# A graph attention stage: exponentials in PSUM, masks on two engines, and the weighted sum with rows as output

## The chip, the cores and the metric

The kernel runs on one core of one Trainium2 chip. Its engines are TensorE (matmuls), VectorE, ScalarE (activations) and GpSimd (which also issues casting DMAs); SyncE issues the other DMAs. The metric is the device time of one execution in microseconds. Before the change the median of three runs is 1001.5 us (1000.11 to 1001.86).

## The reference

x is 4096 nodes of 128 features, adj a 4096 x 4096 matrix of zeros and ones (float32). Four graph layers follow each other, each with a residual and a layer norm. The change touches the first one only:

```python
conv = einsum('nd,hdf->hnf', x, kernels)            # 2 heads, 64 features each
a_self, a_neigh = ...                               # one number for each node and head
scores = elu(a_self[:, :, None] + a_neigh[:, None, :])
mask = exp(adj * NEG_BIG) * NEG_BIG                 # no edge: -1e10
p = softmax(scores + mask)
out = einsum('hnm,hmf->hnf', p, conv)
x = layernorm(x + out)
```

The next layers are products of adj with the nodes (in 8-bit adj, read back by DMA), with the same residual and norm.

## The kernel before

The attention is a loop of 128 **units**, in two blocks of 2048 target nodes (columns). A unit is one block, one head and one tile of 128 neighbours (partitions): a 128 x 2048 tile of weights p, transposed. Six **segments** (half a head, a whole, half, twice) each accumulate in four PSUM banks, 4 to 7; at a segment's end the sums are copied out.

With exp(self) of all targets in a row (ea_row) and the neighbour's numbers as scale and bias by partition, a weight is min(max(ea_row, floor), exp(...)) times the mask. Per unit n:

- **ScalarE** (L662, L659) takes the exponential of the 2048 columns into a two-deep ring in SBUF (ering). For the first 1024 columns of even units and 512 of odd ones the mask goes into the exponent: ScalarE writes ea_row into PSUM (L646, the seed), TensorE adds -2^100 where the complement of the mask is one (L452), and ScalarE reads it back through the exponential (L659). The complement of a mask is made on ScalarE too (L629, comp), once for two units and one load ahead.
- **VectorE** (L908) makes the max/min of all 2048 columns from ea_row and ering into a four-deep ring (xring), and multiplies the columns that were not masked in the exponent by the mask in place (L918).
- **TensorE** (L465) takes convx, 128 neighbours x 65 (64 features and a one), as the stationary operand and the 2048 weights as four moving pieces of 512. The result is 65 x 2048, feature by target. At a segment's end ScalarE copies it to SBUF (L676, oT), TensorE transposes it (L478), and ScalarE copies the transposes to att or att_part (L687).
- **GpSimd** issues the casts (L373): each turns 2048 x 512 of adj to 8 bit in DRAM, in two DMAs. There are sixteen, k = 0 to 15. SyncE then loads a mask with a transposing DMA (L296) into one of four slots (mring); one mask serves four units of a head. Cast 1 waits for mask 0, cast 2 for mask 1, cast 3 for mask 2; the others wait for units (CAST_AT).

The order of all of this is written out by hand in the loops of each engine; semaphores count units. Between units VectorE and ScalarE put in the division by the sum of weights (finish, L971 on), the norm of finished groups of 8 tiles (norm_step, L936), and their halves in 16 bit. After unit 127 the last two groups go through division and norm (L1024 to L1032), while TensorE has begun the next layer (members, L495), which needs the groups (parts1_ready) for its last quarters.

Of the kernel before, what the change touches and what calls it, by code (L numbers as in the profile page):

```python
# [21 lines left out]
def build(nc, x, adj, att_w, att_v, w2, w3, w3_self, out):  # L22
# [33 lines left out]
    BIG = float(2 ** 100)  # L56
    ONES8 = 0x3838
# [7 lines left out]
    BACK_AT, TAKE_AT, FINISH_AT, SCALE_AT = 2, 6, 10, 9  # L65
# [13 lines left out]
    with ctx:  # L79
# [12 lines left out]
        ering = sb("ering", [P, EB, BW])  # L92
        mring = sb("mring", [P, MS, LOAD, BW], bf16)
        comp = sb("comp", [P, CB, PW], int16)
        oT = sb("oT", [FX, BW])
# [24 lines left out]
        mask_bits = mring[:].bitcast(int16)  # L120
        mask_j = mring[:].rearrange("p s t n -> p (s t n)").bitcast(fp8).rearrange(
            "p (s t n j) -> p s t n j", s=MS, t=LOAD, j=2)
        comp_j = comp[:].rearrange("p c n -> p (c n)").bitcast(fp8).rearrange("p (c n j) -> p c n j", c=CB, j=2)
# [3 lines left out]
        sq_junk = ering[:].rearrange("p a (b n) -> p (a b) n", n=GW)  # L127
# [23 lines left out]
        ident_big = sb("ident_big", [P, P], bf16)  # L151
# [45 lines left out]
        comp_made = sem("comp_made")  # L197
        mask_made = sem("mask_made")
        primed = sem("primed")
        seeded = sem("seeded")  # L200
# [6 lines left out]
        back_made = sem("back_made")  # L207
        back_taken = sem("back_taken")
# [50 lines left out]
        def part_of(n):  # L259

            return 0 if n < PLAIN else PART[n % 2]
# [11 lines left out]
        COMP_FIRST = PLAIN // 2  # L273
# [7 lines left out]
        def _(sp):  # L281
# [18 lines left out]
            def load_row(b, h, nth, free):  # L300

                if free:
                    sp.wait_ge(raw_made, free)
# [61 lines left out]
        def _(pool):  # L365
# [18 lines left out]
        def _(pe):  # L384
# [16 lines left out]
            def self_terms(half):  # L401

                pe.wait_ge(xT_copied, NG if half else 2)
                for q in range(2):
                    r = 2 * half + q
                    last = nc.tensor.matmul(ps[:, 6 * (1 - half) + q, :], v_wide,
# [28 lines left out]
            def mask(n):  # L435

                part = part_of(n)
                if not part:
                    return
# [743 lines left out]
```

## Time and profile before

| | |
|---|---|
| median of 3 runs | 1001.5 us |
| profiled execution | 1002.3 us, span 1000.3 us |
| mean granted clock of TensorE | 0.959 |
| TensorE busy | 894.0 us (89%) |
| VectorE busy | 657.9 us (66%) |
| ScalarE busy | 574.4 us (57%) |
| GpSimd busy | 28.0 us (3%) |

The busy time of a group of instructions is its count times the mean duration; a TensorE row overlaps the next one, as its end is modelled, so the pace of TensorE is read from the distance of starts. A float32 matmul appears as two passes (rows). "PEld" is the load of the stationary operand, which runs beside the matmul before. An entry in brackets behind a row is the idle time ahead of it and the instruction that ended it. A slice is a fortieth of the span, 25 us.

### The profile page before, as it was taken

Reading aid. Unit: us, or ns where it says so; the run is one execution under the profiler, and the core shown is the slowest. Engines: PE = TensorE matmul, PEld = TensorE weight load, DVE = VectorE, ACT = ScalarE, POOL = GpSimd, SP = SyncE. Lnnn points to the kernel's source line nnn. Section 1 sums busy time; section 2 is a strip of 40 time slices with the busy share of each in tenths; the row PEclk is TensorE's granted clock in tenths of the full one; section 3 lists DMA queues with packets and bytes.
Section 4 is the critical chain, followed back from the end, with each engine's and each line's share of the span. In section 5 each row is a group of like instructions: output and inputs, shape, how many; then the busy total and the mean of one; then the engine's idle time right before and its main releaser. Section 6 shows DMA issues by size and latency. Waiting matters only on the chain.

```text
span 1000.3 us, 10746 instructions
## 1 busy us (share of the span) xinstructions
PE 894.0 (89%) x3792; PEld 421.1 (42%) x3792; DVE 657.9 (66%) x1054; ACT 574.4 (57%) x708; POOL 28.0 (3%) x36
## 2 busy tenths in 40 slices
PE   7446799999999998999999998999999999999950
PEld 5112233333333332333333367888555554555530
DVE  4836699999999999999999954545333232101038
ACT  2425799999999998999999632221213223010123
POOL 0000010010000100000000000000000000000000
PEclk9777899999999999999999999999999999999985
DMA  8879599989832997238000013566648474746302
GB/s 136 83 85 126 62 77 85 117 84 73 92 84 47 126 67 56 50 77 211 1 0 0 1 53 90 131 161 168 140 113 162 92 168 90 162 112 141 84 1 84
DMA packets 269643, 92.29 MB, mean 92 GB/s; under 512 B 198880, under 2 KB 269216, under 8 KB 269216
## 3 DMA queue, kind: packets, MB, share of 16 engines
q1 hardware_dynamic: 235904, 74.75, 33.9%
q0 software_dynamic: 33280, 16.78, 23.6%
q8 instruction: 26, 0.43, 0.2%
q10 hardware_dynamic: 416, 0.20, 0.1%
q14 instruction: 17, 0.14, 0.0%
HBM read 89.59 MB, written 18.91 MB: 108 GB/s over the span
## 4 chain that ended last, share of the span: by engine, by line
PE 69%; ACT 11%; DMA 10%; DVE 6%; issue 4%; POOL 0%; DVEq 0%; ACTq 0%; POOLq 0%
PE ps L465 30%; PE ps L552 22%; PE ps L495 10%; DMA adj<-in_adj 7%; ACT ering L662 4%; PE ps L452 3%; ACT ering L659 3%; DMA mring<-adj 3%; DVE xring L908 1%; PE ps L573 1%; PE ps L574 1%; ACT comp L629 1%; ACT xn L701 1%; ACT oT L676 1%; DVE xring L1144 1%
## 5 line engine op out<-in xcount | busy, mean ns | idle before, releaser
L465 PE MATMUL ps<-xring,convx 128*65 128x512 f32 x1024 | 468.6, 602 | 15.9 <-DVE xring L918 11.7
L908 DVE SCALAR_TENSOR_TENSOR xring<-ea_row,floor_r,ering 128x2048 f32<-128x2048 f32 x128 | 300.4, 2347 | 49.7 <-ACT ering L662 38.8
L465 PEld LDWEIGHTS ps<-xring,convx 128*65 128x65 f32 x1024 | 141.5, 140 | 282.5 <-issue 251.3
L918 DVE TENSOR_TENSOR xring<-xring,mring 128x1024 f32<-128x1024 f32 (+2 forms) x128 | 194.6, 1521 | 0.0
L662 ACT ACTIVATE ering<-ea_row,e_bias,sc 128x1024 f32<-128x1024 f32 (+2 forms) x128 | 188.5, 1474 | 0.8 <-DVE xring L908 0.7
L659 ACT ACTIVATE ering<-ps,e_bias,sc 128x1024 f32<-128x1024 f32 x122 | 120.0, 984 | 16.4 <-PE ps L452 9.9
L779 ACT ACTIVATE xring<-ps 128x512 f32<-128x512 f32 x16 | 9.6, 597 | 195.7 <-PE ps L552 195.7
L495 PE MATMUL ps<-parts_a,stream 128*128 128x257 f16 x1024 | 116.1, 276 | 4.7 <-DVE parts_a L963 4.7
L552 PE MATMUL ps<-stream,ea_row 128*128 128x512 fp8e4 x512 | 113.0, 380 | 0.0
L552 PE MATMUL ps<-stream,parts_a 128*128 128x512 fp8e4 x512 | 113.0, 380 | 0.0
L495 PEld LDWEIGHTS ps<-parts_a,stream 128*128 128x128 fp8e4 x1024 | 100.7, 99 | 19.6 <-issue 5.8
L646 ACT ACTIVATE ps<-ea_row 128x1024 f32<-128x1024 f32 x122 | 99.4, 814 | 4.2
L629 ACT ACTIVATE comp<-mring 128x1024 int16<-128x1024 int16 x61 | 63.7, 1044 | 44.1 <-DMA mring<-adj 44.1
L452 PE MATMUL ps<-comp,ident_big 128*128 128x512 fp8e4 x183 | 60.7, 387 | 25.5 <-ACT ps L646 25.5
L701 ACT ACTIVATE xn<-xn,shift_n,rstd 128x128 f32<-128x128 f32 (+1 forms) x96 | 39.6, 483 | 76.0 <-DVE shift_n L956 76.0
L1070 DVE TENSOR_SCALAR convx<-ps 128x512 f32 (+1 forms) x8 | 5.5, 692 | 110.5 <-PE ps L574 110.5
L552 PEld LDWEIGHTS ps<-stream,parts_a 128*128 128x128 f16 x512 | 50.2, 98 | 57.0
L552 PEld LDWEIGHTS ps<-stream,ea_row 128*128 128x128 f16 x512 | 50.1, 98 | 57.1
L963 DVE SCALAR_TENSOR_TENSOR parts_a<-xn,parts_a (+2 forms) x12 | 10.5, 872 | 72.7 <-ACT parts_a L708 72.7
L452 PEld LDWEIGHTS ps<-comp,ident_big 128*128 128x128 bf16 x183 | 17.6, 98 | 82.7 <-issue 79.9
L373 POOL DMA_DIRECT2D adj<-in_adj x32 | 27.8, 872 | 354.2 <-DVE xring L918 279.6
L573 PE MATMUL ps<-xring 128*128 128x128 f32 x128 | 25.0, 277 | 1.5 <-ACT xring L782 1.5
(121 smaller groups left out, 404.0 us busy)
## 6 DMA issues: line engine op xcount, KB each, us to landing
adj<-in_adj POOLq DMA_DIRECT2D x32, 512.0 KB, 17.3
stream<-adj SPq DMA_DIRECT2D x7, 2048.0 KB, 9.2
ea_row<-a_rows SPq DMA_DIRECT2D x3, 1024.0 KB, 5.3
xn<-in_x SPq DMA_DIRECT2D x4, 512.0 KB, 9.5
stream<-adj SPq DMA_DIRECT2D x2, 1024.0 KB, 5.6
out<-xn SPq DMA_DIRECT2D x8, 256.0 KB, 2.1
mring<-adj SPq DMA_TRANSPOSE x16, 6.0
stream<-adj SPq DMA_TRANSPOSE x16, 9.7
```

Source lines behind the costliest of these rows:

```text
L452: last = nc.tensor.matmul(ps[:, bank + i, :], ident_big[:], comp_j[:, (n // 2) % CB, cols, n % 2], start=False, stop=True, skip_group_chec ...
L465: last = nc.tensor.matmul(ps[0:FX, 4 + r, :], convx[:, u, h, :], xring[:, n % XB, r * GW:(r + 1) * GW], start=n in STARTS, stop=n + 1 in S ...
L495: last = nc.tensor.matmul(ps[:, 4 * slot + e, 0:2 * D + 1], stream[:, slot, t, first:first + 2 * P - 1:2], parts_a[:, t, :], start=t == 0, ...
L552: last = nc.tensor.matmul(ps[:, slot, :], parts[:, t, half * D:(half + 1) * D], stream_j[:, slot, t // 2, :, t % 2], start=t == 0 and half ...
L573: nc.tensor.matmul(ps[:, 4 + slot, cols], xT[:, slot, cols], w[:, 0, :], start=True, stop=False)
L629: nc.scalar.activation(comp[:, c % CB, :], mask_bits[:, load_of(n) % MS, unit(n)[2] // 2 % LOAD, 0:PW], ACT.Copy, scale=-1.0, bias=float(O ...
L646: nc.scalar.activation(ps[:, bank:bank + part // GW, :].rearrange("p b n -> p (b n)"), ea_row[:, unit(n)[1], 0:part], ACT.Copy).then_inc(s ...
L659: nc.scalar.activation(ering[:, n % EB, 0:part], ps[:, bank:bank + part // GW, :].rearrange("p b n -> p (b n)"), ACT.Exp, bias=e_bias[:, h ...
L662: nc.scalar.activation(ering[:, n % EB, part:BW], ea_row[:, h, part:BW], ACT.Exp, bias=e_bias[:, h, u:u + 1], scale=sc[:, h, u:u + 1]).the ...
L701: last = nc.scalar.activation(node, node, ACT.Identity, scale=rstd[:, at + i:at + i + 1], bias=shift_n[:, at + i:at + i + 1])
L908: nc.vector.scalar_tensor_tensor(out=xring[:, n % XB, :], in0=ea_row[:, h, :], scalar=floor_r[:, h, u:u + 1], in1=ering[:, n % EB, :], op0 ...
L918: nc.vector.tensor_tensor(rest, rest, mask_j[:, load_of(n) % MS, u // 2 % LOAD, part:BW, n % 2], ALU.mult).then_inc(p_made, 1)
```

## The change

1. **Exponentials go to PSUM.** The 2048 columns of a unit are two pieces of 1024, each with its own two banks (0 and 1, 2 and 3). ScalarE writes the exponential of a piece there as soon as VectorE has taken that piece of the unit before. ering, comp, oT, the seeds, the complements, the mask matmuls and ident_big go.
2. **VectorE masks 320 of the 1024 columns of each piece** in PSUM, ahead of the max/min (a masked exponential is zero there, and the min with a positive number keeps it zero). Then it makes the max/min of the piece into xring, now five deep.
3. **GpSimd multiplies the other 704 columns** of a piece by the mask in xring, behind the max/min. Its casts stand in the same queue.
4. **Sums by row.** TensorE takes 128 x 128 blocks of the weights as the stationary operand and the 65 columns of convx as the moving one. The result is target by feature, as att needs it, and is copied there at once (L676's and L687's work becomes one copy; no transposes). The first two blocks of a piece need only VectorE's step, the other six GpSimd's.
5. **First casts in pairs.** Cast 1 waits for a part of x only; masks 0 and 1 wait for cast 1, masks 2 and 3 for cast 3; casts 2 and 3 stand behind units 0 and 1 in GpSimd's queue.

```diff
-    MS, CB, XB, EB = 4, 2, 4, 2
+    MS, XB = 4, 5
     FX = F + 1
-    PART = 1024, 512
-    PW = max(PART)
-    PLAIN = 6
-    AHEAD = 4
+    PIECES = 2
+    PC = BW // PIECES
+    CUT = 320
+    AHEAD = 3
...
-                sp.wait_ge(cast_done[k], 32)
+                sp.wait_ge(cast_done[k | 1 if k < MS else k], 32)
                 if k >= MS:
                     used = max(n for n in range(UNITS) if load_of(n) == k - MS) + 1
-                    sp.wait_ge(p_made, used)
-                    sp.wait_ge(comp_made, used // 2 - COMP_FIRST)
+                    sp.wait_ge(p_made, PIECES * used)
...
-            for k in range(BLOCKS * LOADS):
-                if 1 <= k < MS:
-                    pool.wait_ge(mask_loaded[k - 1], 16)
-                if k >= MS:
-                    pool.wait_ge(p_made, CAST_AT[k - MS])
-                cast(k)
+            def weights(n, k):
+                u = unit(n)[2]
+                load_landed(pool, n)
+                pool.wait_ge(raw_made, PIECES * n + k + 1)
+                cols = slice(k * PC + CUT, (k + 1) * PC)
+                rest = xring[:, n % XB, cols]
+                nc.gpsimd.tensor_tensor(rest, rest, mask_j[:, load_of(n) % MS, u // 2 % LOAD, cols, n % 2],
+                                        ALU.mult).then_inc(p_made, 1)
+            cast(0)
+            pool.wait_ge(x_loaded[2], 16)
+            cast(1)
+            for n in range(UNITS):
+                for k in range(PIECES):
+                    weights(n, k)
+                if n < 2:
+                    pool.wait_ge(mask_loaded[1], 16)
+                    cast(2 + n)
+                if n + 1 in CAST_AT:
+                    cast(MS + CAST_AT.index(n + 1))
...
                     if n and n in STARTS:
                         pe.wait_ge(acc_copied, ROUNDS * (STARTS.index(n) - 1) + r + 1)
-                    last = nc.tensor.matmul(ps[0:FX, 4 + r, :], convx[:, u, h, :],
-                                            xring[:, n % XB, r * GW:(r + 1) * GW],
-                                            start=n in STARTS, stop=n + 1 in STOPS)
+                    for i in range(GT):
+                        first = (r * GT + i) * P
+                        k, inside = divmod(first, PC)
+                        if inside == 0:
+                            pe.wait_ge(raw_made, PIECES * n + k + 1)
+                        if inside <= CUT - CUT % P < inside + P:
+                            pe.wait_ge(p_made, PIECES * n + k + 1)
+                        last = nc.tensor.matmul(ps[:, 4 + r, i * FX:(i + 1) * FX],
+                                                xring[:, n % XB, first:first + P], convx[:, u, h, :],
+                                                start=n in STARTS and i == 0, stop=n + 1 in STOPS,
+                                                skip_group_check=True)
...
             pe.wait_ge(l1_loaded[0], 16)
-            pe.wait_ge(e_made, UNITS)
+            pe.wait_ge(raw_made, PIECES * UNITS)
             pe.wait_ge(parts1_ready, 2)
-            pe.wait_ge(back_taken, ROUNDS * (SEGMENTS - 1))
-            for r in range(ROUNDS):
-                members(0, 2 * r, 2 * r + 2)
-                back(SEGMENTS - 1, r, 4 + r)
-            members(0, 2 * ROUNDS, BT).then_inc(l1_begun, 1)
+            members(0, 0, BT).then_inc(l1_begun, 1)
             pe.wait_ge(l1_loaded[1], 16)
-            pe.wait_ge(back_taken, ROUNDS * SEGMENTS)
+            pe.wait_ge(acc_copied, ROUNDS * SEGMENTS)
...
+                if n in ROW_OF:
+                    act.wait_ge(ea_loaded[ROW_OF[n]], 16)
+                if n:
+                    act.wait_ge(raw_made, PIECES * (n - 1) + k + 1)
+                nc.scalar.activation(e_bank(k), ea_row[:, h, piece(k)], ACT.Exp,
                                      bias=e_bias[:, h, u:u + 1], scale=sc[:, h, u:u + 1]).then_inc(e_made, 1)
...
                     else:
                         act.wait_ge(pv_done, STOPS[g])
-                    nc.scalar.activation(oT[:, r * GW:(r + 1) * GW], ps[0:FX, 4 + r, :], ACT.Copy
+                    nc.scalar.activation(into[:, r * GT:(r + 1) * GT, :],
+                                         ps[:, 4 + r, 0:GT * FX].rearrange("p (i c) -> p i c", c=FX), ACT.Copy
                                          ).then_inc(acc_copied, 1)
...
-            def raw(n):
+            def raw(n, k):
                 b, h, u = unit(n)
-                dve.wait_ge(e_made, n + 1)
+                done = PIECES * n + k
+                if n in ROW_OF:
+                    dve.wait_ge(ea_loaded[ROW_OF[n]], 16)
+                load_landed(dve, n)
+                dve.wait_ge(e_made, done + 1)
+                cut = e_bank(k)[:, 0:CUT]
+                nc.vector.tensor_tensor(cut, cut, mask_j[:, load_of(n) % MS, u // 2 % LOAD,
+                                                         k * PC:k * PC + CUT, n % 2], ALU.mult).then_inc(cut_made, 1)
                 if n >= XB:
                     dve.wait_ge(pv_done, n + 1 - XB)
-                if n in ROW_OF:
-                    dve.wait_ge(ea_loaded[ROW_OF[n]], 16)
+                dve.wait_ge(cut_made, done + 1)
                 nc.vector.scalar_tensor_tensor(
-                    out=xring[:, n % XB, :], in0=ea_row[:, h, :], scalar=floor_r[:, h, u:u + 1],
-                    in1=ering[:, n % EB, :], op0=ALU.max, op1=ALU.min).then_inc(raw_made, 1)
-            def weights(n):
-                part, u = part_of(n), unit(n)[2]
-                load_landed(dve, n)
-                dve.wait_ge(raw_made, n + 1)
-                rest = xring[:, n % XB, part:BW]
-                nc.vector.tensor_tensor(rest, rest, mask_j[:, load_of(n) % MS, u // 2 % LOAD, part:BW, n % 2],
-                                        ALU.mult).then_inc(p_made, 1)
+                    out=xring[:, n % XB, piece(k)], in0=ea_row[:, h, piece(k)], scalar=floor_r[:, h, u:u + 1],
+                    in1=e_bank(k), op0=ALU.max, op1=ALU.min).then_inc(raw_made, 1)
```

Two places show how the rows of an engine change. On TensorE, in the middle of the attention, before (ps is PSUM, the shape is that of the output):

```order
L452 MATMUL ps<-comp,ident_big 128x512 [waits seeded,comp_made]
L452 MATMUL ps<-comp,ident_big 128x512
L465 MATMUL ps<-xring,convx 65x512 [waits p_made]
L465 MATMUL ps<-xring,convx 65x512 x3
L452 MATMUL ps<-comp,ident_big 128x512 [waits seeded,comp_made]
```

and now, one unit:

```order
L450 MATMUL ps<-convx,xring 128x65 [waits raw_made]
L450 MATMUL ps<-convx,xring 128x65
L450 MATMUL ps<-convx,xring 128x65 [waits p_made]
L450 MATMUL ps<-convx,xring 128x65 x5
```

These four rows come twice a unit: sixteen products of 65 moving columns in place of four of 512 and the mask products, with a wait for VectorE ahead of the first two of eight and a wait for GpSimd (p_made) ahead of the other six.

On GpSimd, at the start, before:

```order
L373 DMA adj<-in_adj 128x8x512 x2
L373 DMA adj<-in_adj 128x8x512 [waits mask_loaded0]
L373 DMA adj<-in_adj 128x8x512
L373 DMA adj<-in_adj 128x8x512 [waits mask_loaded1]
L373 DMA adj<-in_adj 128x8x512
```

and now:

```order
L362 DMA adj<-in_adj 128x8x512 x2
L362 DMA adj<-in_adj 128x8x512 [waits x_loaded2]
L362 DMA adj<-in_adj 128x8x512
L371 ISA
L371 TENSOR_TENSOR xring<-xring,mring 128x704 [waits raw_made,mask_loaded0] x2
L362 DMA adj<-in_adj 128x8x512 [waits mask_loaded1]
L362 DMA adj<-in_adj 128x8x512
L371 TENSOR_TENSOR xring<-xring,mring 128x704 [waits raw_made,mask_loaded0] x2
L362 DMA adj<-in_adj 128x8x512 [waits mask_loaded1]
L362 DMA adj<-in_adj 128x8x512
```

Cast 1 moved from behind mask 0 to behind a part of x; casts 2 and 3 stand behind the products of units 0 and 1.

## Rows read from the trace of the kernel before

**Rows 1.** Timeline of two units: start us, us, engine, line, instruction.
```profile
239.03 2.35 DVE L908 SCALAR_TENSOR_TENSOR xring<-ea_row,floor_r,ering 128x2048 f32<-128x2048 f32 x1
242.84 3.60 PE L465 MATMUL ps<-xring,convx 128*65 128x512 f32 x8
...
244.21 1.23 ACT L662 ACTIVATE ering<-ea_row,e_bias,sc 128x1024 f32<-128x1024 f32 x1
245.23 1.22 DVE L918 TENSOR_TENSOR xring<-xring,mring 128x1024 f32<-128x1024 f32 x1
246.55 2.35 DVE L908 SCALAR_TENSOR_TENSOR xring<-ea_row,floor_r,ering 128x2048 f32<-128x2048 f32 x1
...
250.36 1.88 PE L465 MATMUL ps<-xring,convx 128*65 128x512 f32 x4
```

**Rows 2.** Stretch of units 10 to 127: busy us and instructions by engine, clock, DMA.
```profile
108.00:584.00 476.00, 461.29 (x1216) 153.93 (x1217) 456.49 (x308) 442.16 (x468) 20.75 (x24) 0.99 0.59 67
```

**Rows 3.** Timelines of GpSimd and of SyncE's queue; the page's row of GpSimd's queue.
```profile
30.91 1.73 POOL L373 DMA_DIRECT2D adj<-in_adj  x2 [27.80 <-DMA mring<-adj]
...
23.19 30.39 SPq L296 DMA_TRANSPOSE mring<-adj  x2
49.68 3.90 SPq L296 DMA_TRANSPOSE mring<-adj  x1
98.64 3.89 SPq L296 DMA_TRANSPOSE mring<-adj  x1
...
q0 software_dynamic: 33280, 16.78, 23.6%
```

**Rows 4.** Timelines of ScalarE and VectorE at the fourth mask.
```profile
104.72 1.06 ACT L629 ACTIVATE comp<-mring 128x1024 int16<-128x1024 int16 x1 [10.26 <-DMA mring<-adj]
...
108.03 2.35 DVE L908 SCALAR_TENSOR_TENSOR xring<-ea_row,floor_r,ering 128x2048 f32<-128x2048 f32 x1 [9.36 <-ACT ering L662]
```

**Rows 5.** Timelines of TensorE and VectorE at the end of the attention.
```profile
566.67 17.33 PE L465 MATMUL ps<-xring,convx 128*65 128x512 f32 x40
...
586.72 0.70 DVE L976 TENSOR_TENSOR att<-att,att_part 128x520 f32<-128x520 f32 x1 [8.82 <-ACT att L687]
...
611.07 9.15 PE L495 MATMUL ps<-parts_a,stream 128*128 128x257 f16 x67 [3.59 <-DVE parts_a L963]
```

**Rows 6.** Weight loads of 128 float32 columns: timeline, and line L427's durations (ns min/median/max).
```profile
722.61 0.30 PEld L574 LDWEIGHTS ps<-xring 128*128 128x128 f32 x2
...
723.95 0.30 PEld L574 LDWEIGHTS ps<-xring 128*128 128x128 f32 x2
...
26.30 0.29 PEld L427 LDWEIGHTS ps<-m_diag,ones_f 4*128 4x128 f32 x2 [0.76 <-issue]
...
L427 PEld LDWEIGHTS ps<-m_diag,ones_f x2: 182/183/184, 26.3 to 26.4; 4*128 4x128 f32 x2
```

**Rows 7.** Groups by shape (busy us, mean ns), then VectorE's timeline of one norm.
```profile
L918 DVE TENSOR_TENSOR xring<-xring,mring 128x1536 f32<-128x1536 f32 x61 | 106.8, 1750 | 0.0
L662 ACT ACTIVATE ering<-ea_row,e_bias,sc 128x1024 f32<-128x1024 f32 x61 | 75.1, 1231 | 0.0
L918 DVE TENSOR_TENSOR xring<-xring,mring 128x1024 f32<-128x1024 f32 x61 | 74.2, 1217 | 0.0
...
L1115 DVE SCALAR_TENSOR_TENSOR xn<-convx,pn,xn 128x512 f32<-128x512 f32 x8 | 5.7, 738 | 0.0
L1042 DVE TENSOR_TENSOR xring<-xring,ps 128x512 f32<-128x512 f32 x8 | 5.5, 686 | 21.6 <-ACT xring L756 21.6
...
589.28 1.65 DVE L946 BATCH_NORM_STATS2 st<-xn 128x6 f32<-128x128 f32 x8 [0.17 <-DVE xn L989]
...
592.37 0.17 DVE L929 TENSOR_TENSOR var<-rstd 128x8 f32<-128x8 f32 x1
...
594.17 0.17 DVE L956 SCALAR_TENSOR_TENSOR shift_n<-mv,rstd 128x8 f32<-128x8 f32 x1
```

**Rows 8.** TensorE at a change of segment: timeline, and the stretch's busy times and granted clock.
```profile
395.72 5.32 PE L465 MATMUL ps<-xring,convx 128*65 128x512 f32 x8 [2.31 <-ACT oT L676]
...
396.00:400.00 4.00, 4.00 (x6) 1.08 (x5) 4.00 (x5) 4.00 (x6) 0.00 (x0) 0.59 0.29 24
```

More of the change, by code:

```diff
@@ L257, in build, with piece, e_bank @@
         ROW_OF = {segment(1)[0]: 0, segment(3)[0]: 1, segment(4)[0]: 2}
-        def part_of(n):
-            return 0 if n < PLAIN else PART[n % 2]
+        def piece(k):
+            return slice(k * PC, (k + 1) * PC)
+        def e_bank(k):
+            return ps[:, 2 * k:2 * k + 2, :].rearrange("p b n -> p (b n)")
         def load_of(n):
@@ L399, in features, with self_terms @@
                 last.then_inc(conv_made, 1)
[L401 to L406, printed above, removed]
-                                            xT_all[:, r * GW:(r + 1) * GW], start=True, stop=True)
-                last.then_inc(ea_summed, 1)
+            def self_terms(r):
+                nc.tensor.matmul(ps[:, (6, 7, 0, 1)[r], :], v_wide, xT_all[:, r * GW:(r + 1) * GW],
+                                 start=True, stop=True).then_inc(ea_summed, 1)
             for r in range(NG):
-                if r == 3:
-                    self_terms(0)
                 pe.wait_ge(x_loaded[r // 2], 16)
@@ L428, in _ @@
                              skip_group_check=True).then_inc(top4_ready, 1)
+            for r in range(1, ROUNDS):
+                self_terms(r)
             pe.wait_ge(conv_copied, NG)
@@ L432, in _ @@
             nc.tensor.transpose(ps[0:HEADS * NT, 2, 0:P], ea_c, ident_f[:]).then_inc(eaT_made, 1)
[L435 to L439, printed above, removed]
-                pe.wait_ge(comp_made, n // 2 - COMP_FIRST + 1)
-                bank = 2 * (n % 2)
-                if n == PLAIN:
-                    pe.wait_ge(ea_made, 1)
-                    pe.wait_ge(eaT_ready, 1)
-                    for i in range(3):
-                        last = nc.tensor.matmul(ps[:, i, :], ident_big[:], comp_j[:, (n // 2) % CB, 0:GW, 0],
-                                                start=True, stop=True)
-                    last.then_inc(primed, 1)
-                pe.wait_ge(seeded, n + 1 - PLAIN)
-                for i in range(part // GW):
-                    cols = slice(i * GW, (i + 1) * GW)
-                    last = nc.tensor.matmul(ps[:, bank + i, :], ident_big[:], comp_j[:, (n // 2) % CB, cols, n % 2],
-                                            start=False, stop=True, skip_group_check=True)
-                last.then_inc(mask_made, 1)
             def weigh(n):
                 b, h, u = unit(n)
-                pe.wait_ge(p_made, n + 1)
                 if n in STARTS[:2]:
@@ L470, in weigh @@
                 last.then_inc(pv_done, 1)
-            def back(g, r, bank):
-                pe.wait_ge(acc_copied, ROUNDS * g + r + 1)
-                if bank == 3 and g + r:
-                    pe.wait_ge(back_taken, ROUNDS * g + r)
-                for i in range(GT):
-                    last = nc.tensor.transpose(ps[:, bank, i * P:i * P + FX],
-                                               oT[:, (r * GT + i) * P:(r * GT + i + 1) * P], ident_f[0:FX, 0:FX])
-                last.then_inc(back_made, 1)
-            for n in range(UNITS):
-                if n + AHEAD < UNITS:
-                    mask(n + AHEAD)
-                for g in range(SEGMENTS - 1):
-                    if 0 <= n - STOPS[g] - BACK_AT < ROUNDS:
-                        back(g, n - STOPS[g] - BACK_AT, 3)
+            for n in range(UNITS):
                 weigh(n)
@@ L730, in _ @@
             act.wait_ge(ea_made, 1)
+            act.wait_ge(eaT_ready, 1)
             for n in range(UNITS):
-                c = n // 2 + 1
-                if n % 2 == 0 and COMP_FIRST <= c < UNITS // 2:
-                    keep_comp(c)
-                expo(n)
+                for k in range(PIECES):
+                    expo(n, k)
                 for g in range(SEGMENTS - 1):
@@ L746, in _ @@
             sums(SEGMENTS - 1)
-            for r in range(ROUNDS):
-                take(SEGMENTS - 1, r, 4 + r)
             for g in range(BT // LT, NT // LT):
```

87 lines of the change are left out of this document (14 added, 73 removed).

## The prediction

> **What bounds the kernel now.** I read the slices of the page first: TensorE and VectorE are both near nine tenths from slice 5 to slice 23, the attention stage, so no single share says which one sets the time there. Then the timeline of two units in the middle of it [rows 1]. VectorE starts a max/min at 239.03 and the one two units later at 246.55, 7.52 us for two; its four steps there follow each other without a gap. TensorE starts the eight passes of a unit at 242.84 and those of the unit after next at 250.36, 7.52 us again, with three mask matmuls between. Both are full, at 3.76 us a unit. Over the whole stretch from the tenth unit to the last, TensorE is busy 461 of 476 us, VectorE 456 and ScalarE 442 [rows 2]; that is 118 units (10 to 127) in 476 us, 4.03 us each, since the normalisation and the changes of segment lie on top of the 3.76.
>
> Ahead of it the stage starves. A cast of one block of masks takes from its issue at 30.91 to the transposed load at 49.68, 18.8 us, the load another 6.1 (issued 98.64, used 104.72), and the next cast starts only behind that load [rows 3, 4]. So four masks come 25 us apart, and unit 10 starts on VectorE at 108.03, after 9.36 us of idling [rows 4].
>
> Last, the hand-over to the next stage: TensorE ends the attention at 584.0, VectorE begins the last division at 586.72, and the matmuls that need its end start at 611.07 [rows 5]. Behind 611.07 nothing that is changed runs.
>
> **TensorE in the changed unit.** The four products of 512 moving columns become sixteen with a 128x128 block of the weights as stationary operand and 65 moving columns: 32 loads and 32 short passes, and the mask matmuls and transposes back go. The nearest rows are L573 and L574, float32 blocks of 128x128 loaded from the same ring: pairs of loads begin at 722.61 and, six pairs on, at 723.95, so 0.1117 us a load with its 128-column pass beside it [rows 6]. Would 65 columns be faster? L427 loads 128 columns for a pass of 4 columns: two loads of 183 ns each are over in 0.29 us, so the second began 0.107 us after the first [rows 6]. The load is the bound then, and columns saved bring nothing. 32 x 0.1117 = 3.57 us a unit; the ends are 32 x 0.107 = 3.42 and, if load and pass did not overlap (0.107 + 0.056), 5.2, which the L573 rows speak against, since there two such times lie inside 0.1117. I take 3.57. TensorE alone goes from 3.76 to 3.57.
>
> **VectorE.** Per unit two masks of 320 columns and two max/min of 1024 columns replace one max/min of 2048 and 1.5 masks of 1024 on average. A mask step costs 1.217 us at 1024 columns and 1.750 at 1536, thus 1.041 ns a column and 0.151 fixed [rows 7]: 0.484 for 320. A max/min costs 2.347 at 2048 and a like step with a pointer 0.738 at 512 [rows 7]: 1.274 at 1024. That an operand lies in PSUM costs nothing on the reading side (0.686 at 512 columns, the formula gives 0.684) [rows 7]; writing PSUM is in no VectorE row; I take the same, between the cost of nothing and twice the fixed part, 0.15 more a piece. The max/min waits for its own mask step. Such dependent steps begin 0.20 us apart at 0.17 long (nine of them from 592.37 to 594.17) [rows 7], so 0.03 is lost there; independent ones overlap by 0.08 (2.35 long, next at 2.27) [rows 1]. A piece: 0.484 + 0.03 + 1.274 - 0.08 = 1.71, a unit 3.42, at most 3.7. On top: normalising a group takes 5.1 us (589.28 to 594.34) [rows 7], two groups, plus two residuals and four steps at 1.2: 17 us, in units 74 to 103. There VectorE needs 30 x 3.42 + 17 = 120 us where TensorE needs 107; the ring holds three of that back at most, I add 10.
>
> **ScalarE.** One exponential of 1024 columns costs 1.23 [rows 7], two make 2.46 of 3.57; seeds, complements and the copies of sums to the transposes are gone. It refills a PSUM piece while VectorE works on the other for 1.71, so it hides, and would show only above 1.7 a piece. The copy of sums at a segment's change stays, and TensorE waits for it: 2.31 us before 395.72 is the dearest such wait [rows 8]. Five of them at 1.5: 7.5 us.
>
> **GpSimd.** It multiplies 704 columns twice a unit. No row has it multiplying. At VectorE's price the step is 0.151 + 704 x 0.00104 = 0.88 us; if it fetches two operands in turn, 1.62; if it fetches two and stores in turn, 2.35. The last two are multiples of VectorE's row, not measurements; I take the middle, since a general core hardly streams two operands at once, and keep both ends. Two make 3.24, and twelve casts at 1.73 [rows 3] over 118 units 0.18: 3.4 a unit, just under TensorE. Behind a cast the products queue for 1.73 us, which the five-deep ring covers. The Trainium skill, GPSIMD Engine Reference, section 3.1, gives 4497 ns for a two-input float32 step of 2048 columns there; scaled to 704 that is an estimate of 1.59, and with it the sum would stay as it is.
>
> **The first masks.** Cast 0 is done at 23.19 [rows 3]. Cast 1 is now issued once three quarters of x are in, which I take to be well before cast 0 ends. All sixteen casts take 23.6% of sixteen engines' span [rows 3], 14.8 us each when nothing else delays them, so cast 1 ends at about 38, masks 0 and 1 are in at 44 and 48 instead of 31 and 56. GpSimd issues cast 2 behind its first two products at about 49.5 and cast 3 at about 55; both masks wait for cast 3, done at 49.5 + 18.8 + 14.8 = 83 to 86. Masks 2 and 3 arrive at about 91. Units 0 to 7 need 29 us from 44 and are over long before. Unit 8 starts at 91, unit 10 at 98 instead of 108: 10 us won. Two ends: 86 if the casts share well, 101 if each needs its 18.8 and GpSimd is late, which is no gain.
>
> **The sum.** Unit 10 starts at 98; its way through GpSimd to TensorE takes 3; 118 x 3.57 = 421; changes of segment 7.5; VectorE's surplus 10: the attention ends at 539.5 instead of 584.0, 44.5 won. At the hand-over, three of four blocks of sums are copied before TensorE ends, and no transposes come between, so VectorE starts its last division at once and not 2.7 us later; with the chain from 586.72 to 611.07 kept [rows 5], 3.4 won. 1000.3 - 44.5 - 3.4 = 952.4 span. The profiled execution took 1002.3, 2.0 more than its span: 954.4. That run lies 0.8 above the median shown, 1001.5, so 954. Under 0.2% (2 us) either way is what a measurement here can't tell from no change.
>
> **Rivals.**
> *Shared access of VectorE and GpSimd.* In units 74 to 103 some 25 VectorE steps read two operands from SBUF while GpSimd works nine tenths of the time. If each has to let the GpSimd product before it end, half of 1.62 on average, 25 x 0.8 = 20 us come on VectorE's path just where it is already the slower: 974. For it: the two never worked together before, so nothing excludes it. Against: masks and max/min, the 256 hot steps, have one operand in PSUM. The Trainium skill, SBUF — State Buffer, section Who interferes with whom, has this as a rule: a VectorE step with two SBUF inputs and a GpSimd step that reads SBUF exclude each other for a whole instruction. By that rule the time would be 974; no row of before can show it.
> *GpSimd is the bound (the slower side).* The place is the wait of TensorE ahead of block 2 of each piece. The old time is reached when the attention ends at 587.4, the 3.4 of the hand-over lost: (587.4 - 101) / 118 = 4.12 a unit, less 0.18 of casts, 1.97 us a product. From there on the change loses; at 2.35 a unit takes 4.88, the end is at 677 and the time 1091. For it: its price is the only one without a row. Between 1.7 and 1.97 it eats part of the gain, 955 to 1001.
> *TensorE's clock.* The short passes fill half of each load's time. In 396 to 400 the granted clock was 0.59 after a wait of 2.31 us, partly at the lower level of 1.2 GHz, and the eight passes from 395.72 took 5.32 instead of 3.60 [rows 1, 8]. If half-filled passes kept it at 1.2 GHz, a unit would take some 7.1 and the time be near 1400. Against: the slice shows the fall behind a wait and not behind short passes; but L573's passes fill their time, so no row excludes it.
> *The masks come no earlier.* 101 instead of 91: 964.
> *TensorE at 0.107 a load and no surplus:* 118 x 0.15 and half of the 10 less, 932.
>
> **How the numbers follow.** The forecast and its faster neighbour 0.50 (own range 932 to 966), shared access 0.23, late masks 0.07, GpSimd between 0.07, GpSimd slower than the old time 0.06, the clock 0.07. The range takes the first four and stops within the GpSimd case: 930 to 992. Faster: 0.50 + 0.23 + 0.07 + 0.07 = 0.87, of which I give 0.02 to no change and 0.02 to slower for the GpSimd case close to its point: 0.83. No change 0.02. Slower 0.06 + 0.07 + 0.02 = 0.15.
>
> **What would show it.** TensorE's loads at 0.107 to 0.112 apart through a unit; mask and max/min at 0.48 and 1.27; a GpSimd product of 1.5 to 1.7, not over 1.97; unit 10 at 98; small VectorE steps as short as before in units 74 to 103 (with gaps of about a microsecond the first rival holds); granted clock at 1.0. A TensorE that waits for GpSimd in every unit, or loads 0.22 apart, makes the prediction wrong.

## Result and the profile after

The changed kernel takes 1331.4 us (median of four runs, 1331.1 to 1332.4) where the kernel before takes 1001.7 (four runs): 1.329 times the time, interval 1.327 to 1.332. It is slower by a third. The forecast was 954 and its range ended at 992.

The page of the changed kernel: busy times, two lines of the slices (40 slices of 33.2 us), and the costliest groups (line, engine, operation, out<-in, shape, count | busy us, mean ns of one | idle before them and what ended it).

```profile
span 1329.4 us, 16820 instructions
PE 1267.7 (95%) x6582; PEld 1129.5 (85%) x6582; DVE 614.8 (46%) x1309; ACT 423.9 (32%) x507; POOL 426.3 (32%) x292
PE   5699999999999999999999999999999999999990
PEclk9555555555555555555555555556999999999995
L450 PE MATMUL ps<-convx,xring 128*128 128x65 f32 x4096 | 874.3, 417 | 18.1 <-DVE xring L832 17.6
L450 PEld LDWEIGHTS ps<-convx,xring 128*128 128x128 f32 x4096 | 874.0, 333 | 18.5 <-issue 17.8
L371 POOL TENSOR_TENSOR xring<-xring,mring 128x704 f32<-128x704 f32 x256 | 398.4, 1559 | 453.0 <-DVE xring L832 452.8
L832 DVE SCALAR_TENSOR_TENSOR xring<-ea_row,floor_r,ps 128x1024 f32<-128x1024 f32 x256 | 327.8, 1280 | 318.4 <-PE ps L450 302.4
L597 ACT ACTIVATE ps<-ea_row,e_bias,sc 128x1024 f32<-128x1024 f32 x256 | 308.8, 1208 | 454.8 <-DVE xring L832 454.2
L827 DVE TENSOR_TENSOR ps<-ps,mring 128x320 f32<-128x320 f32 x256 | 126.0, 492 | 86.5 <-ACT ps L597 60.6
```

Read the two slice lines together. TensorE is busy nine tenths and more from slice 3 to slice 39, and its granted clock is 5 tenths from slice 2 to slice 27, nearly the whole attention stage, which ends in slice 28. The busy line of TensorE alone would pass for a full engine doing its work; what each pass took says otherwise, 874.3 us for 4096, 0.213 us each, where the forecast had 0.1117. The other engines idle behind it: VectorE waits 302.4 us for TensorE to free a ring buffer, and ScalarE and GpSimd wait for VectorE in turn.

The windows of the changed kernel give the clock with what TensorE did (start:end, length, busy us and instructions of PE, PEld, DVE, ACT and POOL, the granted clock, DMA share, GB/s).

```profile
27.00:30.00 3.00, 0.00 (x0) 0.00 (x0) 2.04 (x2) 2.35 (x3) 0.00 (x0) 1.00 1.23 102
31.00:45.00 14.00, 0.45 (x2) 0.48 (x3) 2.34 (x4) 1.06 (x2) 0.44 (x1) 0.50 0.83 160
84.00:900.00 816.00, 816.00 (x3827) 816.00 (x3826) 425.73 (x550) 302.75 (x276) 395.14 (x264) 0.50 0.33 41
919.00:921.00 2.00, 2.00 (x11) 1.48 (x11) 1.85 (x12) 0.39 (x1) 0.00 (x0) 0.50 0.24 70
921.00:925.00 4.00, 4.00 (x34) 3.35 (x33) 3.49 (x22) 0.88 (x3) 0.00 (x0) 0.89 0.11 31
```

And the timeline of TensorE in the same kernel, at the first products and at the hand-over (start, us, what, count, [idle before it]):

```profile
44.55 1.08 PE L450 MATMUL ps<-convx,xring 128*128 128x65 f32 x4 [17.62 <-DVE xring L832]
...
869.65 49.70 PE L450 MATMUL ps<-convx,xring 128*128 128x65 f32 x232
919.14 3.03 PE L466 MATMUL ps<-parts_a,stream 128*128 128x257 f16 x14
```

TensorE waits 17.6 us for the first masks and the clock falls to 0.50, the lower level of 1.2 GHz. Then comes the row to remember: 816 us in which TensorE has no idle time at all, 3827 passes, and the clock stays at 0.50. It comes back in the last window, behind 919.1, where the short passes end and the next stage's passes of 257 columns begin. 816 us / 3827 x 32 = 6.82 us a unit, where [rows 1] have 3.76.

### The profile page after: what moved, and what is told of

Same layout as the page of the kernel before. It is cut to its first block, busy times and chain, and to the rows that moved or that the text cites. A ratio compares the mean times of both kernels' runs of the same rounds, so it can differ in the third digit from the quotient of the medians.

```text
span 1329.4 us, 16820 instructions
## 1 busy us (share of the span) xinstructions
PE 1267.7 (95%) x6582; PEld 1129.5 (85%) x6582; DVE 614.8 (46%) x1309; ACT 423.9 (32%) x507; POOL 426.3 (32%) x292
## 4 chain that ended last, share of the span: by engine, by line
PE 94%; DMA 3%; DVE 2%; ACT 1%; POOL 0%; issue 0%; SPq 0%; DVEq 0%; POOLq 0%
PE ps L450 66%; PE ps L519 17%; PE ps L466 9%; DMA adj<-in_adj 2%; PE ps L540 1%; PE ps L541 1%; DMA xn<-in_x 1%; DMA mring<-adj 0%; DVE xring L1057 0%; PE ps L529 0%; DVE xn L1028 0%; ACT mring L723 0%; DVE xring L1064 0%; DVE xn L1071 0%; POOL xring L371 0%
## 5 line engine op out<-in xcount | busy, mean ns | idle before, releaser
L450 PE MATMUL ps<-convx,xring 128*128 128x65 f32 x4096 | 874.3, 417 | 18.1 <-DVE xring L832 17.6
L450 PEld LDWEIGHTS ps<-convx,xring 128*128 128x128 f32 x4096 | 874.0, 333 | 18.5 <-issue 17.8
L371 POOL TENSOR_TENSOR xring<-xring,mring 128x704 f32<-128x704 f32 x256 | 398.4, 1559 | 453.0 <-DVE xring L832 452.8
L832 DVE SCALAR_TENSOR_TENSOR xring<-ea_row,floor_r,ps 128x1024 f32<-128x1024 f32 x256 | 327.8, 1280 | 318.4 <-PE ps L450 302.4
L597 ACT ACTIVATE ps<-ea_row,e_bias,sc 128x1024 f32<-128x1024 f32 x256 | 308.8, 1208 | 454.8 <-DVE xring L832 454.2
L827 DVE TENSOR_TENSOR ps<-ps,mring 128x320 f32<-128x320 f32 x256 | 126.0, 492 | 86.5 <-ACT ps L597 60.6
L611 ACT ACTIVATE att<-ps 128x260 f32<-128x260 f32 x16 | 6.2, 387 | 80.5 <-PE ps L450 80.5
L540 PE MATMUL ps<-xring 128*128 128x128 f32 x128 | 24.9, 276 | 1.5 <-ACT xring L701 1.5
L541 PE MATMUL ps<-xring 128*128 128x128 f32 x128 | 24.7, 275 | 0.0
L540 PEld LDWEIGHTS ps<-xring 128*128 128x128 f32 x128 | 20.5, 191 | 4.0 <-ACT xring L701 1.9
L861 DVE BATCH_NORM_STATS2 st<-xn 128x6 f32<-128x128 f32 (+1 forms) x96 | 20.5, 280 | 2.6 <-DVE xn L992 0.9
```

What stands on the lines that cost most here:

```text
L371: nc.gpsimd.tensor_tensor(rest, rest, mask_j[:, load_of(n) % MS, u // 2 % LOAD, cols, n % 2], ALU.mult).then_inc(p_made, 1)
L450: last = nc.tensor.matmul(ps[:, 4 + r, i * FX:(i + 1) * FX], xring[:, n % XB, first:first + P], convx[:, u, h, :], start=n in STARTS and i ...
L540: nc.tensor.matmul(ps[:, 4 + slot, cols], xT[:, slot, cols], w[:, 0, :], start=True, stop=False)
L541: last = nc.tensor.matmul(ps[:, 4 + slot, cols], sT[:, slot, cols], w[:, 1, :], start=False, stop=True)
L597: nc.scalar.activation(e_bank(k), ea_row[:, h, piece(k)], ACT.Exp, bias=e_bias[:, h, u:u + 1], scale=sc[:, h, u:u + 1]).then_inc(e_made, 1)
L827: nc.vector.tensor_tensor(cut, cut, mask_j[:, load_of(n) % MS, u // 2 % LOAD, k * PC:k * PC + CUT, n % 2], ALU.mult).then_inc(cut_made, 1)
```

## Experiments

Eight kernels ran. The kernel before took 1001.5 us beside the first four and 1001.7 beside the others (nine runs each). My theory after the result: the passes of 65 columns are what keep the clock down, and everything else in the change is near its forecast. The rival: the change is slow by itself (the count of loads, the shared ring), and the clock only follows.

**128 moving columns instead of 65.** `e1_wide` is the changed kernel whose passes read both heads' columns, so that 63 columns of each block's result belong to the other head and are never read (WIDE is 128, and WIDE_TO is UNITS, so every unit is wide). The second head's operands are scaled ahead of the loop, since they are now read in it.

```diff
-                if n in STARTS[:2]:
-                    pe.wait_ge(conv_scaled, h + 1)
+                wide = n < WIDE_TO
+                w = WIDE if wide else FX
+                off = h * (HEADS * FX - WIDE) if wide else h * FX
+                if n == 0:
+                    pe.wait_ge(conv_scaled, 2)
...
-                        last = nc.tensor.matmul(ps[:, 4 + r, i * FX:(i + 1) * FX],
-                                                xring[:, n % XB, first:first + P], convx[:, u, h, :],
+                        last = nc.tensor.matmul(ps[:, 4 + r, i * w:(i + 1) * w],
+                                                xring[:, n % XB, first:first + P],
+                                                convx[:, u, :, :].rearrange("p h f -> p (h f)")[:, off:off + w],
```

> The changed kernel with 128 moving columns per block instead of 65 (63 of them from the other head, never read): the same loads, passes twice as long. The second head's features are scaled ahead of the loop. Theory A (passes of 65 columns leave TensorE half idle between loads, and that holds its clock at 1.2 GHz): granted clock 1.0 from the first units on, loads 0.112 us apart instead of 0.213, a unit 3.6 us, total 940 to 960. Theory B (128 float32 weight columns loaded back to back are the reason, whatever the pass): clock stays at 0.5, total 1331. Theory C (clock rises, but VectorE steps with two SBUF operands wait for GpSimd): 960 to 975.

Measured: 960.1 us (956.6 to 964.3, five runs), 0.960 of before, interval 0.958 to 0.962. Nearly twice the columns, 371 us less. The median lies at the upper end of theory A's range, and the clock was not full from the first units on, as A had it: it falls behind each long wait and comes back. From the page of this kernel, and two of its windows:

```profile
PEclk9698999999999998999999999999999999999985
L455 PE MATMUL ps<-convx,xring 128*128 128x128 f32 x4096 | 470.5, 279 | 46.4 <-DVE xring L843 24.3
L455 PEld LDWEIGHTS ps<-convx,xring 128*128 128x128 f32 x4096 | 467.9, 195 | 49.0 <-issue 17.1
L373 POOL TENSOR_TENSOR xring<-xring,mring 128x704 f32<-128x704 f32 x256 | 395.3, 1553 | 105.3 <-DVE xring L843 104.6
...
88.00:92.00 4.00, 4.00 (x34) 4.00 (x34) 3.71 (x5) 2.83 (x3) 3.74 (x4) 0.90 0.23 52
150.00:200.00 50.00, 50.00 (x450) 50.00 (x449) 47.09 (x57) 33.75 (x28) 45.42 (x33) 1.00 0.92 100
```

The same 4096 loads now take 195 ns each instead of 333, and 0.115 us apart (470.5 / 4096) instead of 0.213. The clock, low behind the wait for mask 2, is back within 88 to 92. Behind the attention both kernels take the same: 1329.4 - 919.1 = 410.3 here, 954.7 - 543.9 = 410.8 there. So the whole difference lies in the attention, and with the same count of loads and the same ring it is the clock. The rival is out.

**128 columns in the first 48 units only.** `e2_wide_first` changes one number of `e1_wide`.

```diff
-    WIDE_TO = UNITS
+    WIDE_TO = 48
```

> 128 moving columns in units 0 to 47 only, 65 from unit 48 on. Theory A1 (short passes cannot keep the full clock either): clock 1.0 in units 8 to 47, falls to 0.5 within some microseconds of unit 48, no wait needed; 40 units at 3.6 instead of 6.83 us, total about 1200. Theory A2 (short passes only fail to raise the clock; once it is full it stays): clock 1.0 to the end, total 940 to 960. Theory B (loads are the reason): 1331.

Measured: 1147.5 us (1145.0 and 1150.0, two runs), 1.146 of before, interval 1.143 to 1.149. TensorE's timeline behind unit 47, and the windows of this kernel:

```profile
249.78 48.07 PE L455 MATMUL ps<-convx,xring 128*128 128x65 f32 x429
300.61 11.71 PE L455 MATMUL ps<-convx,xring 128*128 128x65 f32 x55 [2.76 <-ACT att L621]
...
240.00:297.00 57.00, 57.00 (x513) 57.00 (x512) 51.28 (x61) 36.72 (x32) 44.36 (x28) 1.00 0.35 64
301.00:305.00 4.00, 4.00 (x21) 4.00 (x21) 3.69 (x6) 3.19 (x5) 3.99 (x4) 0.50 0.95 167
305.00:600.00 295.00, 295.00 (x1385) 295.00 (x1384) 163.78 (x242) 118.02 (x112) 146.64 (x97) 0.50 0.32 43
```

This splits the theory in two. The passes of 65 columns, which are those from about 241 on, ran 57 us at the full clock, 0.112 us each (48.07 / 429, the piece of the first row), so they do not lower it; and they cost what a load costs, as forecast. Then TensorE waits 2.76 us at a change of segment, the clock falls, and the 295 us that follow, without a gap, leave it at 0.50 with 0.213 us a pass. So neither A1's time (about 1200) nor A2's (940 to 960) came, but one between. `e1_wide`, which differs from unit 48 on only in the width of the passes, has the same wait at the same change (2.71 us, ended at 295.70), and two of its windows show the clock coming back behind it:

```profile
297.00:299.00 2.00, 2.00 (x12) 2.00 (x12) 1.90 (x3) 1.79 (x2) 1.99 (x3) 0.50 1.14 205
301.00:303.00 2.00, 2.00 (x20) 2.00 (x19) 1.90 (x3) 1.21 (x1) 2.00 (x2) 1.00 1.00 60
```

The wait takes the clock away in both; with 128 columns it is back by 301, and with 65 it never came back in the attention (0.50 still from 600 to 730).

**128 columns only behind each wait.** If that is so, four units of 128 columns at the start of each segment should do. `e5_wide_starts` is `e1_wide` with 65 columns in the other 104 units.

```diff
+    FIRST = 4
...
+                short = n - max(start for start in STARTS if start <= n) >= FIRST
+                got = FX if short else WIDE
```

> As e1_wide, but 128 columns only in the first four units of each of the six segments, 65 in the other 104. Theory A2, as e2_wide_first suggests (short passes hold a full clock but cannot bring it back once a wait has dropped it): the clock falls at the waits of a segment's change, comes back in the four wide units behind each, and holds: total 955 to 975. Theory A1 (short passes lose the full clock by themselves after some tens of microseconds, the wait was a coincidence): clock 0.5 for most of each segment, total above 1100.

Measured: four runs, 977.9, 980.1, 996.9 and 997.0 us. The two faster ones have a mean clock of 0.93, the two slower ones 0.91; the profile is the first's. Windows and groups of the profiled run (the groups are those of 150 to 310):

```profile
83.00:142.00 59.00, 56.81 (x265) 56.63 (x266) 37.02 (x45) 26.97 (x26) 38.35 (x28) 0.50 0.86 88
142.00:144.00 2.00, 2.00 (x18) 2.00 (x18) 1.90 (x3) 1.11 (x2) 0.03 (x1) 0.87 0.00 0
155.00:255.00 100.00, 100.00 (x898) 100.00 (x898) 94.18 (x113) 67.81 (x59) 92.21 (x65) 1.00 0.90 91
L459 PE MATMUL ps<-convx,xring 128*128 128x65 f32 x1256 | 140.5, 275 | 0.0
L459 PE MATMUL ps<-convx,xring 128*128 128x128 f32 x180 | 20.5, 275 | 0.0
```

From 83 to 142 the kernel is behind its wait for mask 2, with units past the fourth and so short passes: the clock is 0.50 throughout. The next segment's four wide units begin at about 141, without a wait ahead of them, and bring it to 1.00 by 144. There it stays through the 100 us of short passes from 155 to 255; then come four wide units again, at unit 48, and more short ones. A long pass and a short one take nearly the same, 0.114 and 0.112 us (20.5 / 180, 140.5 / 1256). So in the profiled run both halves of the theory hold, in a third pattern. Its time, 977.9, still lies above the 955 to 975 expected: the theory let every wait stand at a segment's change, but the one for mask 2 is in the middle of the first segment, and the short passes behind it ran 59 us at the low clock. Of the 21.4 us by which the attention ends later than in `e1_wide` (565.3 against 543.9), 20.0 are there already at the start of unit 64 (315.7 against 295.7).

**Sums by column again.** `e3_columns` undoes one part of the change and keeps the rest: four products of 512 moving columns a unit, turned at a segment's change.

```diff
-                    for i in range(GT):
-                        first = (r * GT + i) * P
...
-                        last = nc.tensor.matmul(ps[:, 4 + r, i * FX:(i + 1) * FX],
-                                                xring[:, n % XB, first:first + P], convx[:, u, h, :],
+                    if r % 2 == 0:
+                        pe.wait_ge(p_made, PIECES * n + r // 2 + 1)
+                    last = nc.tensor.matmul(ps[0:FX, 4 + r, :], convx[:, u, h, :],
+                                            xring[:, n % XB, r * GW:(r + 1) * GW],
```

> Sums by row undone, the rest of the change kept: convx is stationary again (65 columns), weights move in pieces of 512, and at a segment's end the sums are copied, turned in their own banks and copied again. Theory A: passes fill their time, clock 1.0, TensorE needs 4 x 0.86 = 3.43 us a unit, VectorE 3.42, five segment changes cost some 4 to 5 us each; total 945 to 970. Theory B: the loads of 128 columns are gone, so the clock is full as well (this run does not part A from B). If exponentials in PSUM or GpSimd's masks were what slows the changed kernel, it stays above 1200.

Measured: 969.6 us (969.5 to 970.9, five runs), 0.969 of before, interval 0.967 to 0.970. From TensorE's timeline of this kernel:

```profile
238.96 2.14 PE L443 MATMUL ps<-ident_f,oT 65*128 65x65 f32 x16 [3.08 <-ACT oT L620]
240.89 56.51 PE L459 MATMUL ps<-xring,convx 128*65 128x512 f32 x128
...
260.00:280.00 20.00, 20.00 (x48) 6.39 (x47) 18.96 (x24) 12.29 (x12) 16.71 (x11) 1.00 0.27 61
```

Eight passes a unit at 56.51 / 128 us are 3.53 us, but this row begins behind a wait, at a lower clock. In the window at 1.00 there are 48 passes in 20 us, 3.33 a unit, against 3.57 for 32 loads: at a full clock the form by row costs TensorE about 0.24 us a unit more. That does not show in the time, since VectorE needs 3.60 (below). What sums by row save is the turning, its 2.14 us and the wait ahead of it at each change, and `e1_wide` is 9.5 us ahead of this kernel. What they cost in the changed kernel is 1331.4 - 969.6 = 362 us.

**First casts in pairs, alone.** `e4_pairs` is the kernel before with that part only.

```diff
-                sp.wait_ge(cast_done[k], 32)
+                sp.wait_ge(cast_done[k | 1 if k < MS else k], 32)
...
-                if 1 <= k < MS:
-                    pool.wait_ge(mask_loaded[k - 1], 16)
+                if k == 1:
+                    pool.wait_ge(x_loaded[2], 16)
+                if k in (2, 3):
+                    pool.wait_ge(mask_loaded[1], 16)
```

> The kernel before with the first casts in pairs alone. If the start is worth what the changed kernel's trace shows (mask 2 loaded at 83 instead of 80, mask 3 with it instead of at 105), unit 10 starts some 10 to 15 us earlier and the total is 988 to 993. Rival: the gain is lost to the complement that ScalarE makes a load ahead, since unit 6 waits for mask 2 (now 3 us later) and the first units start 12 us later: 998 to 1002.

Measured: 993.2 us (991.9 to 993.4, five runs), 0.992 of before, interval 0.990 to 0.993. VectorE's timeline: the wait for mask 2 is over at 84.4, and unit 10 starts at 99.57 and not at 108.03 [rows 4].

```profile
84.37 2.35 DVE L910 SCALAR_TENSOR_TENSOR xring<-ea_row,floor_r,ering 128x2048 f32<-128x2048 f32 x1 [21.98 <-ACT ering L664]
...
99.57 2.34 DVE L910 SCALAR_TENSOR_TENSOR xring<-ea_row,floor_r,ering 128x2048 f32<-128x2048 f32 x1
```

8.5 us earlier, 8.3 us less time: small, but clear of the noise. Taken in this order the steps between the medians are: pairs of casts -8.3 (1001.5 to 993.2), exponentials in PSUM with GpSimd's share of the masks -23.6 (to 969.6), and sums by row -9.5 with 128 columns (to 960.1) or +361.8 with 65 (to 1331.4). Only the first was run as a change of its own; in another order the shares may differ.

**What bounds it with the clock restored.** VectorE is now the slowest. Two pieces of its timeline in `e1_wide`, and all its waits there between 90 and 530 (us in total, times, longest):

```profile
301.27 0.49 DVE L838 TENSOR_TENSOR ps<-ps,mring 128x320 f32<-128x320 f32 x1
301.87 1.28 DVE L843 SCALAR_TENSOR_TENSOR xring<-ea_row,floor_r,ps 128x1024 f32<-128x1024 f32 x1
303.07 0.49 DVE L838 TENSOR_TENSOR ps<-ps,mring 128x320 f32<-128x320 f32 x1
...
DVE xring L843 <- DVE ps L838: 1.4, 3, 0.5
DVE ps L838 <- ACT ps L603: 0.9, 1, 0.9
```

301.27 to 303.07 is 1.80 a piece, 3.60 a unit, and VectorE idles 2.3 of 440 us. TensorE waits for ScalarE's copy of the sums at each change of segment, 4.00, 2.71, 6.88 and 5.44 us in that kernel, since the copy stands behind exponentials of the next units on ScalarE, as many units as AHEAD says. Two edits go at one of these each, and one kernel has both:

```diff
-    CUT = 320
+    CUT = 256
...
-    AHEAD = 3
+    AHEAD = 2
```

> e1_wide with VectorE masking 256 columns of a piece and GpSimd 768. In e1_wide VectorE's piece is 1.795 us (its bound), GpSimd's product 1.53, TensorE's piece 1.78. If VectorE is the bound: VectorE 1.728, GpSimd 1.67, TensorE becomes the bound at 1.78 and behind its waits at segment changes it can no longer catch up; gain 3 to 8 us, total 952 to 957. If GpSimd or its casts are nearer than thought (1.67 + casts, with the steps that VectorE holds up): 960 or more.

> e1_wide with ScalarE's copy of a segment's sums one unit earlier (behind the exponentials of unit 1 of the next segment, not of unit 2). TensorE waits 4.0, 2.7, 6.9 and 5.4 us there and its clock drops behind each. If those waits are on the path: each 3.6 us shorter, and most of the drops gone; total 945 to 952. If VectorE alone is the bound: 958 to 962.

> e1_wide with both edits (256 columns on VectorE, copies one unit earlier). If VectorE and TensorE take turns at 1.795 and 1.78 a piece, only both edits together shorten the stage: total 936 to 946. If each is separate, the sum of e6_cut256 and e7_ahead2.

Measured, five runs each: masks of 256 columns on VectorE 947.0 us (946.2 to 948.0; ratio 0.945, interval 0.944 to 0.947); copies one unit earlier 953.5 (952.5 to 957.7; 0.953, 0.950 to 0.955); both 944.0 (942.3 to 944.8; 0.942, 0.940 to 0.944). The first one's group row and, of the kernel with both, two of TensorE's waits at a change:

```profile
L838 DVE TENSOR_TENSOR ps<-ps,mring 128x256 f32<-128x256 f32 x256 | 108.9, 425 | 30.2 <-DMA mring<-adj 26.2 <-ACT ps L603 3.6
```

```profile
355.40 29.30 PE L455 MATMUL ps<-convx,xring 128*128 128x128 f32 x260 [2.37 <-ACT att_part L621]
...
474.79 5.40 PE L455 MATMUL ps<-convx,xring 128*128 128x128 f32 x46 [0.72 <-ACT att L621]
```

A mask step of 0.425 for 0.492 is 0.134 less a unit, 16 us over 118 units, of which 13.1 show. The waits of 6.88 and 5.44 are now 2.37 and 0.72. Two of the three expectations missed: the first edit gave more than its 952 to 957, and the second lies between its two ranges, 945 to 952 and 958 to 962. The third time is inside 936 to 946, but not for the reason given, since each edit gains alone. The second gains although VectorE hardly idles up to 530: in the last segment TensorE is behind VectorE, and its wait at that change (485.23) falls from 5.44 to 1.86 and the end of the attention from 543.9 to 540.6. The two gains, 13.1 and 6.6, give 16.1 together; the 3.6 missing are about what the intervals of four medians leave open, so whether the two partly take the same time away is not shown. The last kernel beats both given ones; it keeps every part of the change, adds 63 unread columns and changes two constants (CUT and AHEAD).

## Why the prediction was wrong

**TensorE in the changed unit: the failed step.** It took 0.1117 us a load from L573 and L574 [rows 6], rows read at the full clock, and used it for passes half as wide. The count, the overlap of load and pass and "the load is the bound" all held, as 0.112 us in `e2_wide_first` and `e5_wide_starts` shows. What failed is that these 0.1117 us hold at one clock only. The prediction had named the sign of it, loads 0.22 apart. The runs give 0.213 at the other, so 6.82 us a unit and not 3.57: 118 x 3.25 = 384 us. The attention ended at 919.1 and not at 543.9 as in `e1_wide`, 375 us later.

**The clock rival, given 0.07.** It named the mechanism, short passes at 1.2 GHz, with a unit of 7.1 and a time near 1400; 6.82 and 1331 came. (Not quite as named: short passes kept a full clock where they found one.) It was put aside because the slice of [rows 8] shows the fall behind a wait and not behind short passes. That reading was true, and `e2_wide_first` confirms it. It answered the wrong question. The question was whether the clock comes back behind a wait, and the changed kernel has such a wait for certain, the 17.6 us for the first masks, whose end the prediction itself placed at 44. [Rows 8] and the window behind them show the clock coming back under 512-column passes:

```profile
400.00:404.00 4.00, 4.00 (x11) 1.33 (x10) 3.82 (x5) 3.83 (x5) 0.00 (x0) 1.00 0.00 0
```

No row of before shows it coming back under passes of 65, and the sum should have been made at both levels with a far larger chance on the lower. The bounds of this step, 3.42 and 5.2, were both taken at full clock, so the range had no end on the side where the time went.

**VectorE.** The max/min took 1.280 (forecast 1.274) and the mask in PSUM 0.492 (0.484). The dependent step starts 0.11 behind the mask's end (301.87 less 301.76), not 0.03 as in the small SBUF steps: a piece is 1.80 and not 1.71, inside the ends given. So the bound was the wrong engine too: VectorE at 3.60, not TensorE at 3.57.

**ScalarE** took 1.208 for 1.23. The copies at a change of segment cost TensorE 19 us in the four waits of `e1_wide`, against 7.5 for five. The term was sized by the waits of the kernel before, with the copy in another place among ScalarE's steps; with the copy one unit earlier (`e7_ahead2`) the five waits are 0.16, 0.29, 2.21, 3.01 and 1.86, 7.5 together. In the changed kernel itself TensorE is so late that these waits don't appear.

**GpSimd** took 1.559 a product for 1.62, and 1.553 at a full clock of TensorE. It never was the bound, and the rival on the slower side, from 1.97 on, did not come.

**Shared access.** It exists and costs little. Two places of `e1_wide`'s timeline, VectorE beside GpSimd:

```profile
326.38 4.01 DVE L902 TENSOR_TENSOR att<-att,att_part 128x1040 f32<-128x1040 f32 x1
326.28 3.01 POOL L373 TENSOR_TENSOR xring<-xring,mring 128x704 f32<-128x704 f32 x2
...
269.87 1.22 DVE L910 TENSOR_TENSOR att<-att,rden 128x1024 f32<-128x1024 f32 x1
270.10 2.38 POOL L373 TENSOR_TENSOR xring<-xring,mring 128x704 f32<-128x704 f32 x1 [0.27 <-DVE xring L843]
```

VectorE's step with two SBUF operands took 4.01 us beside two GpSimd products of which the first had started 0.1 before it; 128x1024 of the same kind take 1.22. In the second pair VectorE was first, and GpSimd's product took 2.38 instead of 1.53. The first costs VectorE 2.8 us. The small steps of the normalisation showed no such delay (0.16 to 0.17 us each); those between 356 and 410 ran between two products or started just ahead of one. The 20 us of the rival are some 3, estimated from these rows. The Trainium skill, SBUF — State Buffer, section Who interferes with whom, says that the order of issue decides who blocks, and that the access is exclusive. The trace agrees in both pairs on the order; in the first the later one waited for two instructions (GpSimd's products end at 329.29, VectorE's step at 330.39). The forecast erred in taking every VectorE step as the later one.

**First masks.** VectorE starts unit 8, on mask 2, at 83.1 in the changed kernel's timeline and at 82.1 in `e1_wide`'s, against 91. (The load of mask 3 ends later, at 88.4, and holds nothing up.) Of the 8 us, 1.8 are the earlier issue of cast 2 (47.74 for 49.5); from there to the end of cast 3 it took 29.4 us, 18.8 and 10.6, where the forecast had 18.8 and 14.8.

**Hand-over.** VectorE starts its last division before TensorE ends, as forecast, in fact 2.8 us before (916.39 against 919.14), and 1.2 in `e1_wide`.

**The sum with the clock restored.** `e1_wide`'s profiled span is 954.7, the forecast's 952.4; its profiled run was the fastest of five, and its median, 960.1, is 6 above the forecast. The nearness is no proof of the terms, and in part luck: masks 9 us early and waits at the changes 11.5 us dear nearly cancel, VectorE and not TensorE set the pace, and its attention ends at 543.9 instead of 539.5.

**Left open.** What makes a run of `e5_wide_starts` lose 19 us more was not traced, as only the fastest of the four was profiled; the theory is shown for that run. Why the clock fell behind some waits and not behind others of like length is open too. Nor was a width between 65 and 128 tried.

## What to carry to other kernels

Before a TensorE price is used, read the granted clock in the row's window and ask what the engine will issue right behind its waits in the new kernel; make the sum at both levels where the passes there are of a shape that no row shows bringing the clock up. A busy share of 95% says nothing of pace: divide busy time by the count of passes. Columns that nobody reads cost next to nothing here, where the load is the bound, and they were worth 371 us.

## What the hardware showed that was not expected

- TensorE worked 816 us without a gap at a granted clock of 0.50 (1.2 GHz). The same float32 loads with 128 columns behind each began at the same level behind a wait, and the clock was back within the window 88 to 92.
- Passes of 65 columns ran 57 and 100 us at 1.00 once the clock was there, and some 57, 295 and 816 us at 0.50 once it was not. In each of these stretches the clock stayed what it was at their start.
- In `e7_ahead2` TensorE waited 2.21 us up to 292.16, and the clock was 1.00 in 294 to 297; in the kernel before it was 0.59 behind a wait of 2.31 [rows 8].
- A float32 pass of 65 columns with its load is 0.112 us at 1.00 and 0.213 at 0.50; one of 128 columns takes as long at 1.00, 0.111 (50 / 450 in `e1_wide`).
- VectorE's step on a result that it has just written to PSUM starts 0.11 us behind the end of the step that wrote it (301.87 against 301.76); the steps in SBUF of [rows 7] start 0.03 behind.
- A two-operand VectorE step that started just behind GpSimd took 4.01 us instead of some 1.2, and a GpSimd product that started just behind such a VectorE step 2.38 instead of 1.53: in these pairs the second one pays.
